# Two transformer layers on one core: the first cross attention projected for four batches at once and written out without loops, values placed on chip, self-attention by pairs of groups

**Profiler page.** How to read it: one execution, slowest core, us unless ns; L and a number is a source line. 1 busy time by engine, 2 the same in 40 slices (tenths; PEclk the granted TensorE clock), 3 DMA queues, 4 the chain that set the end, 5 groups by cost and what they waited for, 6 DMA issues and landing times. The chain is left out here.

```text
span 928.4 us, 18328 instructions
## 1 busy us (share of the span) xinstructions
PE 751.2 (81%) x5180; PEld 636.3 (69%) x5180; DVE 562.3 (61%) x1488; ACT 458.2 (49%) x1139; POOL 342.8 (37%) x480
## 2 busy tenths in 40 slices
PE   5699997299855499999996299969538999999990
PEld 4578886133544399999996178856427999999990
DVE  0689995199556356556652166530476888888860
ACT  1445553144441256565552044433116888888870
POOL 5334442244430625555335233310013544455421
PEclk9989998555875599999998599989658999999995
DMA  7233330940140434555523368720054677776822
GB/s 201 81 94 109 102 87 26 108 167 0 57 120 0 147 124 128 135 136 138 128 23 33 82 178 221 221 81 1 1 193 166 199 232 228 226 196 192 232 29 82
DMA packets 71970, 113.88 MB, mean 123 GB/s; under 512 B 24279, under 2 KB 60536, under 8 KB 69080
## 3 DMA queue, kind: packets, MB, share of 16 engines
q1 hardware_dynamic: 52914, 93.50, 31.6%
q0 software_dynamic: 15744, 16.62, 11.5%
q10 hardware_dynamic: 3270, 3.28, 1.2%
HBM read 96.63 MB, written 18.35 MB: 124 GB/s over the span
## 5 line engine op out<-in xcount | busy, mean ns | idle before, releaser
L1236 POOL DMA_INDIRECT acc<-f_ys,f_at_y x64 | 112.3, 1755 | 174.8 <-DVE f_ys L1344 75.5
L1322 DVE TENSOR_TENSOR f_h_lo<-f_g,f_h_hi 128x256 fp32r<-128x256 f32 (+1 forms) x192 | 97.8, 509 | 87.6 <-ACT f_h_hi L1281 84.6
L1301 DVE TENSOR_TENSOR w_lo<-raw,w_hi 128x512 fp32r<-128x512 f32 x192 | 131.0, 688 | 30.0 <-ACT w_hi L1261 25.7
L1407 PE MATMUL f_ps_y<-w_hi,f_h_hi 128*128 128x256 f32 (+1 forms) x512 | 145.0, 283 | 0.4
L1407 PE MATMUL f_ps_y<-w_lo,f_h_hi 128*128 128x256 f32 (+1 forms) x512 | 143.5, 280 | 0.0
L1407 PE MATMUL f_ps_y<-w_hi,f_h_lo 128*128 128x256 f32 (+1 forms) x512 | 143.3, 280 | 0.0
L1389 PE MATMUL f_ps_h<-f_x_hi,w_hi 128*128 128x256 f32 (+1 forms) x384 | 128.0, 333 | 11.7 <-ACT f_h_hi L1281 6.2
L1261 ACT CAST w_hi<-raw 128x512 fp32r<-128x512 f32 x176 | 111.1, 631 | 24.6 <-PE f_ps_y L1407 20.1
L1389 PE MATMUL f_ps_h<-f_x_lo,w_hi 128*128 128x256 f32 (+1 forms) x384 | 122.4, 319 | 0.0
L1389 PE MATMUL f_ps_h<-f_x_hi,w_lo 128*128 128x256 f32 (+1 forms) x384 | 122.1, 318 | 0.0
L1407 PEld LDWEIGHTS f_ps_y<-w_hi,f_h_hi 128*128 128x128 f32 (+1 forms) x512 | 95.7, 187 | 4.9 <-DVE f_h_lo L1322 2.0
(11 more groups left out here) (242 smaller groups left out, 1533.2 us busy)
## 6 DMA issues: line engine op xcount, KB each, us to landing
raw<-in_w_f SPq DMA_DIRECT2D x22, 2048.0 KB, 11.3
ctxT<-in_ctxT SPq DMA_DIRECT2D x16, 361.0 KB
e_ctxT<-in_ctxT SPq DMA_DIRECT2D x16, 361.0 KB, 4.1
ctxN<-in_ctx SPq DMA_DIRECT2D x16, 256.0 KB
raw<-in_w_f SPq DMA_DIRECT2D x8, 512.0 KB, 6.4
e_ctxN<-in_ctx SPq DMA_DIRECT2D x16, 256.0 KB
e_mask<-in_mask SPq DMA_DIRECT2D x16, 180.5 KB
f_b<-in_be SPq DMA_DIRECT2D x16, 128.0 KB
```

The costliest lines, as they stand in the source:

```text
L1236: pool.indirect_dma_start(acc, bass.IndirectOffsetOnAxis(ap=at_y[0:size(m), b.u, m:m + 1], axis=0), ys[0:size(m), b.u, m, :], None, bounds ...
L1301: dve.tensor_tensor(w_lo[:, b.u, c], raw[:, b.u, c], w_hi[:, b.u, c].bitcast(F32), ALU.subtract).then_inc(d_w, 1)
L1322: dve.tensor_tensor(h_lo[:, f % RING, :], g[:, f % 2, :], h_hi[:, f % RING, :].bitcast(F32), ALU.subtract).then_inc(d_h, 1)
L1407: mm = pe.matmul(ps_y[b.u][0:size(m), m * D:(m + 1) * D], l, r, start=(f == 0 and k == 0 and m % 2 == 0), stop=(f == FC - 1 and k == 2), s ...
```

**Timings so far.**

- time, three runs: 939.16 us median (935.88 to 939.18)
- profiled execution, own time: 930.18 us
- its span: 928.4 us
- TensorE / VectorE / ScalarE / GpSimd busy, share of span: 81% / 61% / 49% / 37%
- granted TensorE clock, mean of the span: 0.868
- granted clock, 80 to 100 us / 200 to 220 us: 1.00 / 0.50

**Computes.**

```python
x = x + cross_attention(layernorm(x), ctx, top_k=32)      # ctx: 16 x 361 x 256, a top-32 softmax over 361
ln1 = layernorm(x_normed) * w + b ; qkv = ln1 @ Wqkv.T    # 16 query heads, 8 key/value heads of 16
x = x + expert_block(self_attention over the 16 rows, per token column b=0..99)
x = x + second_cross_attention ; x = x + second_expert_block
```

**Patch.** The first cross attention is written out without a loop. Queries and the Q, K and value projections are computed for four batches at once (400 columns for each weight). The normalisations' multiply-adds go from VectorE to ScalarE, and those of the input are made in groups of four. The large weights and the context of this stage are kept in the buffer `raw` that later holds expert weights. The values go from `V` straight to `VX`, by eight small transfers per batch. Self-attention, also written out, takes two groups of four columns per step; ScalarE makes the keys; queries and values are read in place. The fold of the second cross attention's `A` moves from the router stage to the start of self-attention. Cut to its core:

```diff
 def first_cross_attention(nc, io, keep):
+        lent = lambda k, at, n: keep.raw[:, k, at:at + DC * n].rearrange("p (c d) -> p c d", c=DC)
...
+            def place_v(s):
+                q, k = s // 4, s % 4
+                sp.wait_ge(a_bank, order["values", q, 0] + 1)
+                    for g in range(G):
+                        sp.dma_start(keep.VX[g * T + s:g * T + s + 1, :, g * HD:(g + 1) * HD],
+                                     V[0:B, q, k * P + g * HD:k * P + (g + 1) * HD].unsqueeze(1)
+                                     ).then_inc(keep.ld_vx[q], 16)
...
-            def store_v(b):
-                sp.wait_ge(a_qkv, done(b.s))
-                sp.dma_start(keep.values[b.s], V[0:B, b.u, :]).then_inc(st_v[b.u], 16)
...
-            pipeline(sp, [(load_T, 2), (load_N, 1), (store_v, -3)])
+            for n in range(0, S + 8):
+                if n + 2 < S:
+                    load_T(n + 2)
+                if 0 <= n - 8 < S:
+                    place_v(n - 8)
+                if 2 <= n + 1 < S:
+                    load_N(n + 1)
...
         @block.scalar
+            def norm_x(s):
+                g, k = s // 4, s % 4
+                act.wait_ge(g_nb, g + 1)
+                need(act, s_yT, (s - 4) // 2 + 1)
+                act.activation(y[0:B, k, :], X[0:B, s, :], ACT.Identity, bias=nb[0:B, g % 2, k:k + 1],
+                               scale=rs[0:B, g % 2, k:k + 1]).then_inc(a_y, 1)
...
+            def norm_x1(s):
+                act.wait_ge(g_nb1, s + 1)
+                act.activation(Y1[0:B, s, :], X[0:B, s, :], ACT.Identity, bias=nb1[0:B, s % 2:s % 2 + 1],
+                               scale=rs1[0:B, s % 2:s % 2 + 1]).then_inc(a_Y1, 1)
...
         @block.vector
-            def norm_x(b):
-                dve.wait_ge(g_rs, done(b.s))
-                dve.tensor_scalar(y[0:B, b.u, :], X[0:B, b.s, :], mv[0:B, b.u, 0, 0:1], rs[0:B, b.u, 0:1],
-                                  ALU.subtract, ALU.mult).then_inc(d_y, 1)
...
         @block.tensor
+            def fill(use):
+                _, kind, g, part = use
...
+                if kind == "values":
+                    for i in range(4):
+                        for c in range(DC):
+                            mm = pe.matmul(bank[k % 2][0:B, i * P:(i + 1) * P], zT[:, g % 2, c, i * B:(i + 1) * B],
+                                           wqkvT[:, c, 3 * P:4 * P], start=(c == 0), stop=(c == DC - 1))
...
+                if kind == "query":
+                    lhs, rhs = A[:, :, part * P:(part + 1) * P], yT[:, g % 2, :, :]
+                else:
+                    lhs, rhs = wqkvT[:, :, part * P:(part + 1) * P], zT[:, g % 2, :, :]
+                for c in range(DC):
+                    mm = pe.matmul(bank[k % 2][:, 0:GB], lhs[:, c, :], rhs[:, c, :], start=(c == 0), stop=(c == DC - 1))
...
-            def query(b):
-                pe.wait_ge(a_yT, done(b.s))
-                for c in range(DC):
-                    for k in range(DC):
-                        pe.matmul(ps_q[:, c * B:(c + 1) * B], A[:, k, c * P:(c + 1) * P], yT[:, b.u, k, :],
-                                  start=(k == 0), stop=(k == DC - 1))
...
+            fold_A()
+            for n in range(-4, S + 7):
...
+                if n == -1:
+                    scores(0)
+                    fold_W()
...
+BLOCKS = [range(k, min(k + 2, GROUPS)) for k in range(0, GROUPS, 2)]
...
 def self_attention(nc, io, keep):
-            sp.wait_ge(keep.vx_zero, 4)
-            for g in range(G):
-                    sp.dma_start(VX[g * T:(g + 1) * T, :, g * HD:(g + 1) * HD],
-                                 keep.values[:, :, g * HD:(g + 1) * HD]).then_inc(vx, 16)
...
+            def keys(q):
+                need(act, s_sc, q - 1)
+                first, n = 4 * BLOCKS[q][0], 4 * len(BLOCKS[q])
+                for g in range(G):
+                    last = act.activation(Ks[:, q % 2, 0:n, g, :], K[:, first:first + n, :], ACT.Identity, bias=0.0,
+                                          scale=keep.kmask[:, g:g + 1])
+                last.then_inc(a_k, 1)
...
+                for i, r, b in members(q):
+                    mm = pe.matmul(ps_s[q % 2][32 * r:32 * r + 32, i * P:(i + 1) * P], Q[:, b, :, :],
+                                   Ks[:, q % 2, 4 * i + r, :, :], start=True, stop=True)
...
+                for i, r, b in members(q):
+                    at = i * P + 32 * r
+                    mm = pe.matmul(ps_o[q % 2][32 * r:32 * r + 32, i * P:(i + 1) * P], exT[:, q % 2, at:at + 32],
+                                   VX[:, b, :], start=True, stop=True)
...
+            fold()
+            scores(0)
```

More of the change, by code:

```diff
@@ L127, in pipeline, with need, shared_banks @@
         step(n)
+def need(eng, what, count):
+    if count > 0:
+        eng.wait_ge(what, count)
+def shared_banks():
+    uses = []
+    for n in range(-4, S + 7):
+        g, part = divmod(n - 7, 4)
+        if 0 <= g < S // 4:
+            uses.append((n, "values", g, 0) if part == 0 else (n, "project", g, part - 1))
+        if n % 4 == 2 and (n + 2) // 4 < S // 4:
+            uses += [(n, "query", (n + 2) // 4, c) for c in range(DC)]
+    return uses
 def first_cross_attention(nc, io, keep):
@@ L193, in first_cross_attention @@
[L193 to L203, removed]
@@ L212, in first_cross_attention @@
         col = keep.col
+        uses = shared_banks()
+        order = {u[1:]: k for k, u in enumerate(uses)}
         block = ctx.enter_context(nc.Block())
@@ L255, in _ @@
             act.wait_ge(keep.ld_consts, 16)
-            act.wait_ge(g_const, 3)
+            act.wait_ge(g_const, 4)
             for k, name in enumerate(("bq", "bv")):
                 for c in range(DC):
[L259 to L263, removed]
@@ new lines, in scores @@
+            def scores(s):
+                act.wait_ge(s_sc, s + 1)
+                act.wait_ge(a_A, 3)
+                need(act, a_sc, s - 1)
+                act.activation(qb[0:B, s % 2:s % 2 + 1], ps_s[s % 2][0:B, CTX:CTX + 1], ACT.Identity,
+                               bias=bqWk[0:B, DC:DC + 1]).then_inc(a_qb, 1)
+                act.wait_ge(a_qb, s + 1)
+                need(act, d_pr, s - 1)
+                act.activation(sc[0:B, s % 2, :], ps_s[s % 2][0:B, 0:CTX], ACT.Identity,
+                               bias=qb[0:B, s % 2:s % 2 + 1]).then_inc(a_sc, 1)
@@ new lines, in exponent, with turned_p, attended @@
+            def exponent(s):
+                act.wait_ge(d_max, s + 1)
+                act.activation(ex[0:B, s % 2, :], sc[0:B, s % 2, :], ACT.Exp, bias=nmax[0:B, s % 2:s % 2 + 1],
+                               scale=1.0 / D ** 0.5).then_inc(a_ex, 1)
+            def turned_p(s):
+                act.wait_ge(s_prT, s + 1)
+                act.copy(prT[:, s % 2, 0:2, :], ps_p[:, 0:2 * B])
+                act.copy(prT[0:CK[2], s % 2, 2, :], ps_p[0:CK[2], 2 * B:3 * B]).then_inc(a_prT, 1)
+            def attended(s):
+                act.wait_ge(s_av, s + 1)
+                act.copy(avT[:, s % 2, :, :], ps_av).then_inc(a_av, 1)
@@ L313, in turned_z @@
                 last.then_inc(a_zT, 1)
-            def projected(b):
-                act.wait_ge(s_qkv, done(b.s))
-                act.wait_ge(st_v[b.u], b.loaded)
-                act.copy(K[:, :, b.s], ps_qkv[:, 2 * B:3 * B])
-                act.copy(Q[:, :, :, b.s].rearrange("p b j -> p j b"),
-                         ps_qkv[:, 0:2 * B].rearrange("p (j b) -> p j b", j=QJ))
-                act.copy(V[0:B, b.u, :], ps_qkv[0:B, 3 * B:3 * B + P]).then_inc(a_qkv, 1)
-            pipeline(act, [(turned_y, 1), (turned_p, -1), (exponent, 0), (turned_z, -3), (query, 1), (attended, -1),
-                           (projected, -3), (scores, 1)])
+            for n in range(-4, S + 7):
+                if n == -2:
+                    fold_A()
+                if 0 <= n - 1 < S:
+                    turned_p(n - 1)
+                if 0 <= n < S:
+                    exponent(n)
+                if 0 <= n + 1 < S:
+                    scores(n + 1)
+                if n == -1:
+                    fold_W()
+                if 0 <= n - 1 < S:
+                    attended(n - 1)
+                if n % 4 in (1, 2) and n + 3 < S:
+                    turned_y(n + 3 if n % 4 == 1 else n + 4)
+                if 0 <= n - 3 < S:
+                    turned_z(n - 3)
+                for use in uses:
+                    if use[0] == n:
+                        emptied(use)
+                if 0 <= n - 2 < S:
+                    norm_x1(n - 2)
+                    norm_y1(n - 2)
+                if n % 4 in (0, 1) and n + 4 < S:
+                    for s in (n + 4, n + 5) if n % 4 == 0 else (n + 5, n + 6):
+                        norm_x(s)
@@ L362, in _ @@
+            pool.wait_ge(keep.ld_consts, 16)
+            clear(0)
+            for n in range(-4, S + 2):
+                if n % 4 == 0 and (n + 4) // 4 < GROUPS4:
+                    norm_x((n + 4) // 4)
+                if -4 <= n < -1:
```

(271 more changed lines are left out.)

575 lines of the change are left out of this document (269 added, 306 removed).

**Estimate beforehand.** TensorE and VectorE were both full in the loop, TensorE then the only limit; ScalarE was to limit self-attention. Start 9, loop 11, placement -5, self-attention 4: 19 us off 939.2, 920; predicted 919, between 904 and 932.

**After the run.** New time over old: 1.047, so slower.

The changed kernel took 981.72 us as the median of four runs (977.96 to 984.27), beside 937.52 us for the kernel before: a ratio of 1.047, with an interval of 1.043 to 1.052. It is 44 us slower, where 20 us less were forecast. The profiled execution spans 980.2 us, 51.8 more than the span before. That is 7.6 us more than the medians differ by: the profiled execution before, with 930.18 us, was a short one.

What follows compares the result with a forecast made beforehand.

Steps and rivals of the forecast that it cites:

- the price of a small issue: Placing the values on chip: each of the 128 transfers of 100 pieces was put at 0.35 us.
- The number of issues at the end: Behind the last values: 32 small transfers of the last group, about 11 us, 6 hidden by removed projections, 5 lost.
- the way to a slower kernel: Small transfers at about 1.2 us of SyncE each hold back the loop's loads; some 948 us; slower given 0.06.
- Self-attention: 4 us gained were forecast: Self-attention: the wait for values goes, ScalarE makes the keys, about 7 us of start; only 4 us gained.
- The wait of 12.49 us for the values: In self-attention before the change, waiting for the values took 12.49 us; the wait was to go.
- it added up ScalarE's work: Self-attention: keys, exponent and two copies, 4.3 us per pair, 56 us for thirteen, make ScalarE the new limit.
- The loop of the cross attention: 11 us were forecast: First cross attention's loop: 400 columns per weight and normalisations moved to ScalarE gain 11 us over the loop.
- the only limit: Cross attention's loop: with three normalisations moved off VectorE, some 1.4 us a batch with a fourth such step, TensorE alone limits.
- The start: 9 us were forecast: Kernel's start: needing only the first fold and four rows of x, the first scores may come 9 us earlier.
- TensorE's saving per batch: Cross attention's loop: query and projection with 400 columns per weight give back 0.7 us a batch.
- ScalarE had room: Cross attention's loop: ScalarE, busy 11.56 of 20 us, can take the normalisations from VectorE.

**Why the prediction was wrong.**

**The main cause.** The values were placed by 128 small transfers of 100 pieces, and each held its issuing queue for 0.74 us, one starting every 0.79. After 143.33 us SyncE had 72 left, which ran to 199.89, while the last computation of the stage had begun at 164.27. The next block waited for that queue: it began at 202.2 us instead of 168.9. With the values taken by way of DRAM again, and all else kept, the kernel took 945.06 us beside 934.41 for the one before: 35 of the 44 us are the placement. With the last 24 of the small transfers issued by ScalarE's queue instead, the kernel took 963.61 and the next block began 17.3 us earlier; SyncE's queue kept its 0.79 us each beside the second one, so issuing, and not moving, was the limit.

**The step that failed there** was the price of a small issue, put at 0.35 us from eight issues of 1600 pieces that took 11.14. Measured were 0.79, over twice as much. The number of issues at the end was also wrong: 32, those of the last four batches, were counted, and 72 stood there. The queue places one batch per step in program order, interleaved with loads that wait for the pipeline, so it fell behind values that had long been ready. Together 72 x 0.79 = 57 us where the sum had 11. The prediction did name this as the way to a slower kernel, but asked 1.2 us an issue for it; 0.79 was enough. Even a queue that never waited would have been late: the first values were ready at 88.9 us, and 128 x 0.79 = 101 us later it is 190.

**Self-attention: 4 us gained were forecast.** The new form loses. With the self-attention and router stage of before put back, and the direct placement kept, the kernel took 956.99 us, 22 less by the ratios (1.047 less 1.024), and self-attention's stage, from its first issue to the projection's first product, 54.9 us instead of 81.2. The wait of 12.49 us for the values did go, as forecast. But the step of two groups takes 5.59 us, where 4.3 were forecast and two steps of the old form take 4.0 (its score products start 1.98 us apart). The step of the prediction that failed here is the limit: it added up ScalarE's work. ScalarE works only 36.30 of 60 us: keys (2.44 us), scores, VectorE's three steps, exponent and copy follow each other in a circle, because in ScalarE's order the keys stand behind the exponent that waits for the scores. Making the keys first, with the same work, took the step to 4.89 us, the stage to 71.4 and the kernel to 970.56, 7 us less by the ratios. Of the 9.8 us in the stage 2.3 came from 6 us in which the clock was granted at 1.00, which left 7.5 of the 26 for the order. The start holds 7.3: the new form's first scores come 8.75 us after the block begins, behind a load and the fold, the old form's after 1.4. The last 11 or 12 are what is left over, put down to the chain through TensorE: with the keys first a step took 4.89 us at a clock of 0.50 and 3.75 at 1.00. No run took that chain away.

**The loop of the cross attention: 11 us were forecast.** The work fell as reckoned: from 60 to 140 us TensorE's from 78.23 to 69.74 us and VectorE's from 76.76 to 63.90. But the fifteen steps between the first and the last selection took 111.6 us instead of 113.4, 7.4 each (111.1 to 111.6 in all six kernels with the new stage): some 2 us gained. The step that failed is from work to time: TensorE was called the only limit, and then stood idle for 10 of the 80 us. It waited 6.7 us for ScalarE's second normalisation before it could turn it, and VectorE waited 6.2 for the output. That the chain between the engines now sets the step is read from these waits; no run took one of them away. The stretches before and after, and the groups of the kernel after (busy, mean ns, then idle time before and its releaser):

```profile
60.00:140.00 80.00, 78.23 (x600) 68.42 (x599) 76.76 (x263) 46.25 (x151) 33.45 (x72) 1.00 0.34 100
60.00:140.00 80.00, 69.74 (x397) 50.75 (x396) 63.90 (x209) 51.64 (x129) 32.05 (x103) 0.98 0.36 96
```

```profile
L534 DVE SCALAR_TENSOR_TENSOR X<-ps_o,pinv,X 100x256 f32<-100x256 f32 x10 | 4.8, 475 | 6.2 <-PE ps_o L684 6.2
...
L692 PE MATMUL ps_z<-consts,z 100*128 100x100 f32 x20 | 3.8, 271 | 6.7 <-ACT z L374 6.7
...
L363 ACT COPY avT<-ps_p 128x200 f32<-128x200 f32 x11 | 3.6, 325 | 5.8 <-PE ps_p L674 5.8
```

**The start: 9 us were forecast, 0.2 came in this trace, and 0.6 to 2.6 in the five others with the same start.** The first transpose did begin earlier, at 16.1 us instead of 24.06, but the first scores only at 26.7 instead of 27.1. x now stands behind the first weights in SyncE's queue, where ScalarE's queue had loaded it before; its first statistics ran at 11.00 us, and in the kernel before at 5.14:

```profile
5.14 0.43 DVE L371 BATCH_NORM_STATS2 st<-X 100x6 f32<-100x256 f32 x1 [5.14 <-DMA X<-in_x]
```

Four batches must then be normalised and turned, and two query products of 400 columns follow, before the first scores. What the shorter fold gave was spent on the larger group: the step that failed is that only the fold was taken off the start, and the group of four not added to it.

**What was right.** The wait for the values went, TensorE's saving per batch was the right size, and ScalarE had room. With placement and self-attention both put back, the cross attention alone took 925.70 us beside 934.53: some 9 us gained (4 to 17 by the interval), where 20 had been counted for its start and loop. Its trace shows 1.3 us of it at the start, 2.1 in the loop, 0.7 behind it and 2.8 in self-attention, nearly all in the shorter wait for the values.

**What to carry to other kernels.**

Price a transfer by what it holds its issuing queue, from a row with the same form, and count how many stand behind the last result; 128 cheap transfers are a serial chain of 100 us. When an engine is relieved or given a new task, follow one step around through all in-order engines before dividing work by time: here two full engines fell to 87% and 80%, and the step went from 7.6 to 7.4 us. When a change joins several parts, judge each alone: one part gained 9 us, and two took 35 and 22 away, as far as undoing each shows.

**What was not expected of the hardware.**

- An issue whose destination is one partition, with 100 pieces of 64 bytes, holds SyncE's queue for 0.74 us and ScalarE's for 0.75 (medians), while eight with 1600 such pieces from DRAM into 16 partitions held it for 1.30 each in the kernel before (one every 1.39), and a load of 361 KB for 0.38. Sixteen times the pieces cost less than twice the time, so the cost is by the transfer and its form more than by the piece; which part of the form was not tried.
- Two queues that issue such transfers at the same time did not slow each other much: SyncE's kept 0.79 us each. ScalarE's started one every 0.85, two of its 24 issues taking 1.3 us or more; whether that is its own price or that of the company was not tried.
- TensorE's clock stood at 0.50, its lower level of 1.2 GHz, all through self-attention in the kernel before, in the one after and with the old form started late. In the 20 us ahead of it TensorE had worked 12.83 us in the kernel before (149 to 169 us, clock 0.72) and none in the one after; even the old form, busy 97% from 205 to 250 us, kept the low clock there. Yet with the keys made first, 1.00 was granted from 251 to 257 us, after TensorE had been busy 6.91 us of the 10 from 240 to 250.
